# GpSimd's encoder-weight split after the second sequence's token split, and query spectra split between the lag searches and the one-hot work

## The diff under test

GpSimd's `enc0` rest additionally waits for all four pieces of `x1_lo` (the rests of the normed tokens of both sequences), and its `enc1` rest for the third piece of `cT_lo` (the first context rest of sequence 1). In VectorE's list the lag work is cut in two: `top_lags` keeps the searches (`max`, `max_index`), and a new `turned` takes the lag differences, which ScalarE's exponential reads, and the one-hot tensor. For sequence 0 the two rests of the query spectra of sequence 1 now stand between them; for sequence 1 the two follow each other as before.

```diff
@@ GpSimd
                 pool.wait_ge(s["sp_lo"], 2)
+                pool.wait_ge(s["x1_lo"], TT * B)
                 weight("enc0")
+                pool.wait_ge(s["cT_lo"], 3)
                 weight("enc1")
                 real_part(1)
@@ VectorE
                         nc.vector.max_index(tix[:, k, :], top[:, k, :], line).then_inc(s["top_idx"], 1)
+
+                def turned(b):
                     nc.vector.tensor_tensor(pr5[:, :, :], top[:, :, 0:TOP], top[:, :, 0:1].to_broadcast([P, C, TOP]), ALU.subtract).then_inc(s["diff"], 1)
                     dve.wait_ge(s["top_idx"], C * (b + 1))
...
                 normed_rest(1)
-                hot_at = top_lags(0)
+                top_lags(0)
                 rests("fxq_hi", "fxq_lo", 2, fx, DQ[1])
+                hot_at = turned(0)
                 rests("cT_hi", "cT_lo", 2, cT, (3, 4))
...
-                hot_at = top_lags(1)
+                top_lags(1)
+                hot_at = turned(1)
```

## The program it belongs to

```python
x = _layernorm(x + ssm_block(x))                       # scan over tokens, post-norm
Q, K, V = heads(x @ wq), heads(ctx @ wk), heads(ctx @ wv)          # 16 heads of 32
corr = irfft(rfft(Q) * conj(rfft(K)), n=256)
top_vals, top_idx = top_k(corr, 5)                     # five lags of each channel
w = softmax(top_vals)
out = sum_i w[..., i] * V rolled by top_idx[..., i] % 32 inside the head
x = _layernorm(x + merge(out) @ wo)
h = sigmoid(x @ enc_w + enc_b)                         # 512 -> 1024
...                                                    # top-2 of 8 experts, sigmoid
x = _layernorm(x + norm(sigmoid(rates @ dec_w + dec_b)))   # 1024 -> 512
```

## The kernel as it stood

| what | value |
|---|---|
| device time, median of 3 (lowest to highest) | 210.68 us (208.74 to 211.45) |
| profiled execution: its own time / span of its slowest core (core 2) | 210.72 us / 208.9 us |
| spans of the 8 cores | 204.4 to 208.9 us |
| mean granted TensorE clock, of the 8 cores | 0.964 (cores 2 and 7) to 0.989 |
| busy share: PE, PEld, VectorE, ScalarE, GpSimd | 91%, 77%, 73%, 56%, 39% |
| granted clock in the slices 67.9 to 78.3 us, in tenths | 8, 8 (9 around them) |
| chain that ended last: PE, DVE, POOL | 59%, 16%, 11% |
| VectorE `eh<-bank,eh`, one operand in a PSUM bank, 128x512 | 686 ns mean; a pair took 1.29 us at 136.22, inside GpSimd's `dec_lo` split (133.33 to 137.93) |

### Profiler output for the unedited kernel

The page is one execution under the profiler, slowest core; times in us unless marked ns, Lnnn a source line. Parts: engine busy times, 40 slices in busy tenths (PEclk is TensorE's granted clock), DMA queues, the critical chain, the costliest instruction groups (busy, mean ns, idle before and its releaser), DMA issues.

```text
span 208.9 us, 2904 instructions; the slowest of 8 cores (204.4 to 208.9 us)
## 1 busy us (share of the span) xinstructions
PE 189.7 (91%) x1062; PEld 160.6 (77%) x1062; DVE 152.7 (73%) x292; ACT 117.7 (56%) x192; POOL 81.7 (39%) x62
## 2 busy tenths in 40 slices
PE   6869999999995699999999999899999999999950
PEld 5646977997784489968799989867788877878940
DVE  2265799987899988999683772379898794576664
ACT  3475359686783003352768994675977738912220
POOL 2005828999979219401010000441786710012221
PEclk9995799999999889999999999999999999999995
DMA  4999999400159209999300000000000000001111
GB/s 154 255 309 180 332 311 345 171 5 0 48 98 222 37 14 205 240 220 295 141 3 0 2 0 3 0 0 0 0 6 0 0 0 0 3 0 50 50 41 61
DMA packets 12558, 19.84 MB, mean 95 GB/s; under 512 B 2688, under 2 KB 4928, under 8 KB 12544
## 3 DMA queue, kind: packets, MB, share of 16 engines
q1 hardware_dynamic: 12304, 19.53, 34.7%
q10 hardware_dynamic: 144, 0.10, 0.1%
q0 software_dynamic: 96, 0.03, 0.1%
HBM read 18.58 MB, written 1.05 MB: 94 GB/s over the span
## 4 chain that ended last, share of the span: by engine, by line
PE 59%; DVE 16%; POOL 11%; DMA 4%; issue 4%; SPq 3%; ACT 2%; POOLq 0%; DVEq 0%
PE bank L847 32%; PE bank L1013 11%; PE bank L837 10%; DMA xin<-in_x_dram 4%; POOL wq L440 3%; DVE x_hl L1245 3%; PE bank L976 3%; DVE tix L1369 2%; PE bank L900 2%; DVE top L1368 1%; POOL rstd L427 1%; POOL wo L440 1%; POOL xb L418 1%; POOL wv L440 1%; DVE fx L1245 1%
## 5 line engine op out<-in xcount | busy, mean ns | idle before, releaser
L440 POOL TENSOR_TENSOR dec_lo<-dec_raw,dec_hi 128x2048 fp32r<-128x2048 f32 x2 | 9.2, 4612 | 31.1 <-DVE act L1245 23.4
L1013 PE MATMUL bank<-gT,enc_hi 128*128 128x256 f32 (+1 forms) x104 | 18.7, 310 | 0.3 <-ACT gT L528 0.3
L431 POOL TENSOR_TENSOR rstd<-var,mhalf 128x1 f32<-128x1 f32 x8 | 4.4, 552 | 33.3 <-DVE var L1569 33.3
L1013 PEld LDWEIGHTS bank<-gT,enc_hi 128*128 128x128 f32 x104 | 14.9, 191 | 1.4 <-DVE x L1405 0.6
L1245 DVE TENSOR_TENSOR act<-sig,act 128x512 fp32r<-128x512 f32 (+1 forms) x11 | 7.1, 643 | 11.5 <-ACT sig L735 11.4
L837 PE MATMUL bank<-wq,fx 128*128 128x512 f32 x48 | 13.5, 436 | 2.2 <-DVE fx L1245 2.0
L837 PEld LDWEIGHTS bank<-wq,fx 128*128 128x128 f32 x48 | 9.9, 212 | 5.2 <-DVE fx L1245 2.6
L847 PE MATMUL bank<-k,e1b 128*128 128x512 f32 (+1 forms) x36 | 13.4, 380 | 0.5 <-DVE k L1496 0.5
L1533 DVE SCALAR_TENSOR_TENSOR eh<-bank,eh 128x512 fp32r<-128x512 f32 x16 | 10.7, 686 | 3.5 <-ACT eh L763 3.4
L427 POOL TENSOR_TENSOR rstd<-var,mhalf 128x2 f32<-128x2 f32 x6 | 4.7, 780 | 21.6 <-DVE var L1280 21.6
L847 PE MATMUL bank<-k,e1a 128*128 128x512 f32 (+1 forms) x36 | 12.9, 367 | 0.0
(11 more groups left out here) (240 smaller groups left out, 555.6 us busy)
## 6 DMA issues: line engine op xcount, KB each, us to landing
enc_raw<-in_L_ffn_enc_w_dram SPq DMA_DIRECT2D x2, 1024.0 KB, 13.2
e1a_raw<-in_L_ffn_e_w_dram SPq DMA_DIRECT2D x2, 1024.0 KB, 11.6
dec_raw<-in_L_ffn_dec_w_dram SPq DMA_DIRECT2D x2, 1024.0 KB, 15.7
cin<-in_ctx_dram SPq DMA_DIRECT2D x2, 512.0 KB, 13.3
wk_raw<-in_L_xattn_wk_dram SPq DMA_DIRECT2D x1, 1024.0 KB, 11.9
wv_raw<-in_L_xattn_wv_dram SPq DMA_DIRECT2D x1, 1024.0 KB, 17.3
wq_raw<-in_L_xattn_wq_dram SPq DMA_DIRECT2D x1, 1024.0 KB, 18.1
wo_raw<-in_L_xattn_wo_dram SPq DMA_DIRECT2D x1, 1024.0 KB, 15.5
```

Of the source, the lines that this page charges most:

```text
L431: nc.gpsimd.tensor_tensor(rstd2[:, k, i:i + 1], var2[:, k, i:i + 1], mhalf[:, 0:1], ALU.pow).then_inc(s["rstd2"], 1)
L440: nc.gpsimd.tensor_tensor(lo, raw, hi, ALU.subtract).then_inc(s["pool_lo"], 1)
L1013: mm = nc.tensor.matmul(enc_bank(k, tokens)[:, tokens], enc[i][:, c, here], gT[:, j, c, tokens], start=(i, j, c) == (0, 0, 0), stop=j == 1 ...
```

## Timing with the edit

The edit saved 1.3% of the run time.

The change makes the kernel faster by 1.3%: 207.93 us (205.34 to 209.93) against 211.6 us (208.74 to 213.82), medians of 20 runs each, ratio 0.9867 with a 95% interval of 0.9836 to 0.9898. The ratio leaves disturbed runs out, so it is nearer to 1 than the two medians are; it stands for about 2.8 us.

The account below looks back on a forecast made before the run. TensorE was taken to be bound by VectorE, which stands still while GpSimd splits. Of 5.9 us removed, part comes back, leaving 4.2: 210.7 - 4.2 = 206.5, stated as 206.6 us, range 204.0 to 209.8.

Parts of the forecast that it names:

- What bounds the stretch: Token rests to value products: TensorE bound by VectorE, which stands still while GpSimd splits; token rests 5.68 us instead of 1.28.
- Which operations are held: VectorE beside GpSimd's splits: operations reading SBUF alone wait for GpSimd's running one to end; with a bank operand they do not.
- What is removed: TensorE's gaps before transform (2.18 us) and query projection (1.99), plus some 1.7 for slow query products: 5.9 us.
- What comes back: Second split, 67.5 to 72.5, meets sequence 0's softmax weights at about 70, delaying sequence 1's spectra; 4.2 us left.
- The reordering: Query rests no longer stand behind the lag differences; with token rests ending at about 60.2, values end near 76, not 82.2.
- The sum: Whole kernel: 5.9 us removed, part given back, 4.2 left; 210.7 - 4.2 = 206.5, stated as 206.6 us.
- The strongest way to the other side: Context rests, reading banks, held too: values wait until 73, TensorE idles 3 us, lower clock eats the rest: 211.5 us.

## Looking back

### Why the prediction was right or wrong

**What bounds the stretch, right.** The prediction read VectorE as standing still while GpSimd splits the encoder weight. With both waits alone the pair of token rests took 1.29 us instead of 5.68 and the value products came 11.7 us after the first correlation instead of a median 16.6; with the reordering alone one token rest still took 5.11 us. That is the main cause of the gain: GpSimd's two splits of 4.6 us each no longer hold VectorE ahead of the token rests and the query rests for which TensorE waits (gaps of 2.18 and 1.99 us on the slowest core, both gone). The Trainium skill says the same, "SBUF — State Buffer", section "Who interferes with whom": a VectorE instruction with two SBUF inputs contends with a GpSimd instruction that reads SBUF, one with at most one SBUF input outside the two-port modes does not, and the loser is blocked for the whole instruction. The trace agrees: during the same pair of splits one subtraction of two SBUF tiles took 5.11 us, and a pair that reads banks 1.27 us together.

**Which operations are held, drawn in the wrong place.** The prediction's words were that an operation which reads SBUF alone waits; its examples had two operands. That is too wide: in the kernel after, a sum over 128x20 and a reciprocal of 128x4, each with its one operand in SBUF, took 0.17 and 0.18 us inside the second split, and the two-operand softmax weights right behind them 2.61 us. Yet one operand is no safety either. With the first wait alone a masking of 128x32 uint32, SBUF to SBUF, lasted 4.59 us on one core, and on seven the cast to float32 behind it 4.41 to 4.43 us, up to the end of the splits. The same section of the Trainium skill counts `cast` and `tensor_scalar` (the masking) among the operations that can enter a two-port mode and then contend; the trace agrees with these two, against 0.17 to 0.18 us elsewhere. The forecast did not suffer, since the only operation that it placed inside a split, the softmax weights, has two operands.

**What is removed, over-sized; this is the step that missed.** The prediction took 5.9 us out: gaps of 2.18 and 1.99 us and 1.7 us for slow query products, all from core 2, the slowest of the profiled execution. The mechanism is right, but core 2 was the dearest case. Its 16 query products took 5.54 us (5.51 on core 3); on the six other cores they took 4.06 to 4.09, so that even on core 2 the slow products cost 1.5 us and not 1.7. On cores 1, 4 and 7 the clock fell earlier, ahead of the second gap, and was partly hidden in it: the gap was 0.53 to 0.82 us there instead of 1.99. Windows of core 5 and core 2 before, TensorE alone, from the first product behind the second gap to the value products (a stretch, its length, busy time, granted clock):

```profile
core 5: us, PE busy (x), PEclk, DMA share, GB/s
68.76:72.68 3.92, 3.92 (x16) 1.00 0.00 0
```

```profile
core 2: us, PE busy (x), PEclk, DMA share, GB/s
70.88:76.25 5.37, 5.37 (x16) 0.68 0.00 0
```

Core 2 ran a part of this stretch at 1.2 GHz, after it had idled 2.18 and 1.99 us; core 5 had idled as long (2.17 and 1.97 us) and kept 2.4 GHz, and core 3 fell after less (1.37 and 1.97 us). Over the 8 cores the stretch from the first correlation to the value products shrank by 4.1 to 6.3 us, median 4.85. The Trainium skill, "TensorE: Matmul & The Clock Gate", section "HAM oscillation", describes a kernel in which each wait of TensorE for its next data throttles the engine, so that the products behind it start cold; the waits there are longer than these. Here gaps of about 2 us did so on one core and not on another, so the term had to be weighed, not added whole.

**What comes back, right in place and near in size.** The prediction said that the second split would meet the softmax weights of sequence 0 and delay the spectra; it left 4.2 us net, so 1.7 to 2.0 given back. The split ran from 66.95 to 71.57 and not from 67.5 to 72.5: its 4.62 us were taken for 5.0, as the two splits before the change were themselves drawn out (4.96 and 5.06 us). The weights lasted 2.61 us instead of 0.18, and 1.84 us came back before and inside the second correlation. With the second split moved behind them those 1.84 us were gone (20.4 us from the first correlation to the mixing instead of 22.2), though the kernel as a whole was no faster (ratio 0.988): the split then met the lag work of sequence 1, and the cores ran at a lower mean granted clock (0.966, against 0.971 of the kernel before on that chip).

**The reordering, credited for what the waits did.** The prediction had the query rests gain because they no longer stand behind the differences. With the waits alone, in the old order, TensorE waited for them no longer either: the kernel took 207.57 us (ratio 0.982, 0.972 to 0.992), and the stretch from the first correlation to the mixing was 21.7 us against 22.2 with the whole change. Alone, without the waits, the new order does help, by 2.5 us in that stretch.

**The sum.** 4.2 us were forecast, 2.8 measured; in the stretch 3.0. With the median core's 4.85 us removed instead of core 2's, the same sum comes to 4.85 - 1.84 = 3.0 us. On core 2 itself the stretch went from 26.7 to 22.2 us, 4.5 less, so the sum was near for the core from which it was read and too large for the kernel. 207.93 us lies in the range, which was 5.8 us wide; and the median of 3 from which the forecast started, 210.7, lay below the 211.6 of 20 runs. The strongest way to the other side, bank operands held as well, did not come about: the context rests took 1.28 us as a pair, the second of them inside the second split.

### What to carry to other kernels

Before GpSimd is given a long SBUF operation, list what VectorE does in that time and ask of each piece whether it is held, and who stands behind it: here the same split cost nothing beside reads from banks, 1.8 us before the softmax weights, and everything that its move had gained when it held a 32-column masking or cast ahead of the query rests. Two changes that remove the same wait do not add up, so try each alone: with the waits in place the reordering gained nothing. And take the terms of a sum from several cores, above all the products that run at a lower clock behind a gap: here they cost 1.5 us on core 2 and nothing on core 5.

### What was not expected of the hardware

- GpSimd waits for VectorE too, and a held VectorE operation can get in between two GpSimd operations that follow each other. Before the change the two splits took 4.96 and 5.06 us, against 4.56 to 4.64 with the token rests out of the way. The first started at 59.03, while the first token rest ran (58.87 to 59.55). The held second rest ended at 64.55, 0.56 us after the first split and inside the second, which took 0.4 to 0.5 us more than without it. With the first wait alone a masking got through at the same seam on seven of eight cores.
- Behind a short gap the clock fell on some cores and not on others: with the second split moved late, behind a gap of 1.24 to 1.25 us in the same place, one core ran the next 5.1 us at a granted clock of 0.63 and another at 1.00.
- A drop that lies ahead of another wait is partly free: before the change, cores that had lost 1.1 to 1.4 us in the 14 transform products (3.00 and 3.35 us instead of 1.94) waited 0.82 and 0.53 us for the query rests instead of 1.97.
